# Loads split over two queues, and another order of rounding, copies and attention in a Perceiver layer

## The edit

ScalarE's queue issues the loads of x and of one quarter of the key weights (part 1 of xw_k), and SyncE's issues the rest. ScalarE runs a one-element Square ahead of its first wait for weights. GpSimd rounds piece 2 alone; VectorE rounds the other five, and the steps of the pieces stand in other places of its list. A weight scale is the maximum of two values, the block's top and a constant set once, instead of a multiply and a maximum; the factor 6 goes into later constants, so sixth_x goes too. watch_q is split into top_q(0), top_q(1) and join_q, which stand later. TensorE's list has attend_a(0, ...) ahead of scores_a(1) and turn_weights(1, 2), loses two warm-up products of the down stage, and has down(1, 0) ahead of bound_heads. ScalarE's copies, squares and exponentials are reordered; square_ctx(0) stands between copy_v(0) and exp(1), and square_w(3) behind copy_o(0). The hunk of the path for all keys, where sixth_x is dropped too, is left out.

```diff
--- before.py
+++ after.py
@@ -26,6 +26,9 @@
 GRID_BASE = 1.5 * 2.0 ** 22
 GRID_SLOPE = (0.14 * 2.0 ** 22) ** 0.5
 BELOW_ONE = 1.0 - 2.0 ** -24
+TOP = 6.0
+UNITS = TOP * BELOW_ONE
+LEAST = 1e-12
 
 
 class Steps:
@@ -69,7 +72,7 @@
     HT = P // SD
     KC = -(-SK // P)
     KR = SK - (KC - 1) * P
-    POOL_PIECES = (0, 3)
+    POOL_PIECES = (2,)
     WK_PARTS = 4
     CTX_PARTS = 4
     SLAB = B * SK * D // P
@@ -136,7 +139,8 @@
         fh_scale, fh_inv = (sb(n, [P, T, FB]) for n in ("fh_scale", "fh_inv"))
         f_hqT = kT
         f_out = sb("f_out", [P, T, D])
-        w_amax, w_scale, w_inv = (sb(n, [P, NPIECE, FB]) for n in ("w_amax", "w_scale", "w_inv"))
+        w_amax = sb("w_amax", [P, NPIECE, FB, 2])
+        w_scale, w_inv = (sb(n, [P, NPIECE, FB]) for n in ("w_scale", "w_inv"))
 
         b_wk = guT[:].rearrange("p k n -> p (k n)")[:, 0:KD * XI].rearrange("p (k n) -> p k n", k=KD)
         b_sum = sb("b_sum", [P, H])
@@ -351,9 +355,8 @@
 
                 sp.dma_start(flat(keysT[:]), keys_T).then_inc(l_keys, 16)
                 load_wk(0)
-                sp.dma_start(x0[:], x.rearrange("(t p) d -> p t d", p=P)).then_inc(l_x, 16)
-                for part in range(1, WK_PARTS):
-                    load_wk(part)
+                load_wk(2)
+                load_wk(3)
                 load_gu(0)
                 sp.dma_start(flat(wq[:]), xw_q.rearrange("p k n -> p (k n)")).then_inc(l_wq, 16)
                 sp.dma_start(flat(wv[:]), xw_v.rearrange("p k n -> p (k n)")).then_inc(l_wv, 16)
@@ -508,23 +511,22 @@
                 root(0, 1, 1)
                 masks_and_zeros()
                 bound_weights()
-                round_w(0)
                 quantise(0)
                 quantise(1)
-                round_w(3)
+                round_w(2)
                 quantise(2)
                 quantise(3)
                 root(1, 0, 0)
-                square_top_q()
                 root(1, 1, 1)
+                quantise(4)
+                quantise(5)
                 residual(0)
                 residual(1)
-                quantise(4)
-                quantise(5)
                 root(2, 0, 0)
                 root(2, 1, 1)
                 round_h(0, 0)
                 round_h(0, 1)
+                square_top_q()
                 scale_back_h(1)
                 all_keys_if_needed(pool)
 
@@ -870,23 +872,23 @@
                 project_av(0)
                 scores_a(0)
                 project_aqk(1)
+                project_av(1)
                 turn_weights(0, 1)
-                project_av(1)
-                turn_weights(1, 2)
-                scores_a(1)
                 attend_a(0, 0)
                 attend_a(0, 1)
+                scores_a(1)
+                turn_weights(1, 2)
+                turn_ao(0)
                 turn_weights(2, 3)
-                turn_ao(0)
+                project_ay(0)
                 turn_weights(3, 4)
-                project_ay(0)
                 attend_a(1, 0)
-                turn_weights(4, 5)
                 attend_a(1, 1)
-                turn_weights(5, 7)
+                turn_weights(4, 6)
                 turn_ao(1)
-                turn_weights(7, 9)
+                turn_weights(6, 8)
                 project_ay(1)
+                turn_weights(8, 9)
                 turn_fx(0)
                 turn_weights(9, 10)
                 gate(0, 0)
@@ -904,10 +906,9 @@
                 turn_fh(0, 1)
                 down(0, 1)
                 turn_fh(1, 0)
-                warm_down(1, 2)
                 turn_fh(1, 1)
+                down(1, 0)
                 bound_heads()
-                down(1, 0)
                 down(1, 1)
                 bound_tops()
 
@@ -1023,6 +1024,10 @@
                     act.wait_ge(s_fxt, n + 1)
                     copy(f_xqT[:, n % T], turned(own(n % T, 1)[:, 0:D])).then_inc(s_fxc, 1)
 
+                def load_square():
+                    act.wait_ge(s_ident, 1)
+                    activation(silu_of_one[:], ident[:, 0:1], ACT.Square)
+
                 def load_silu():
 
                     act.wait_ge(s_masks, 1)
@@ -1032,7 +1037,7 @@
                     act.wait_ge(s_fg, 2 * n + i + 1)
                     if n == 0 and i == 0:
                         act.wait_ge(s_wq, NPIECE)
-                    activation(f_act[:, n % T, HALF[i]], gate_of(n % T, i), ACT.Silu).then_inc(s_fact, 1)
+                    activation(f_act[:, n % T, HALF[i]], gate_of(n % T, i), ACT.Silu, scale=TOP ** -2).then_inc(s_fact, 1)
 
                 def square_h(n, i):
                     act.wait_ge(s_fhs, 2 * n + i + 1)
@@ -1097,6 +1102,9 @@
                                 stage(n, i)
                 step.count_on(s_act)
 
+                act.dma_start(wk[:, 1, 0:XI // 2], xw_k[:, 1, 0:XI // 2]).then_inc(l_wk[1], 16)
+                act.dma_start(x0[:], x.rearrange("(t p) d -> p t d", p=P)).then_inc(l_x, 16)
+                load_square()
                 square_wk()
                 copy_xn(0)
                 copy_k(0)
@@ -1107,41 +1115,41 @@
                 copy_q(0)
                 copy_q(1)
                 exp(0)
+                square_w(2)
                 copy_v(0)
-                square_w(2)
+                square_ctx(0)
                 exp(1)
+                copy_o(0)
                 square_w(3)
-                square_ctx(0)
-                copy_o(0)
+                copy_v(1)
                 square_ctx(1)
-                copy_v(1)
                 copy_o(1)
+                square_w(4)
                 square_ctx(2)
                 copy_axn(0)
+                square_w(5)
                 spread_ak(0)
                 copy_aq(0)
                 copy_axn(1)
                 copy_av(0)
-                square_w(4)
-                square_w(5)
                 exp_a(0, 0)
                 exp_a(0, 1)
                 spread_ak(1)
                 copy_aq(1)
-                square_ctx(3)
                 copy_weights(0, 1)
                 copy_av(1)
-                copy_weights(1, 3)
+                copy_weights(1, 2)
                 copy_ao(0)
-                copy_weights(3, 4)
+                copy_weights(2, 3)
                 exp_a(1, 0)
                 exp_a(1, 1)
+                copy_weights(3, 4)
                 load_silu()
-                copy_weights(4, 7)
+                copy_weights(4, 6)
                 copy_ao(1)
-                copy_weights(7, 9)
-                copy_weights(9, 10)
+                copy_weights(6, 10)
                 copy_fx(0)
+                square_ctx(3)
                 silu(0, 0)
                 copy_fx(1)
                 silu(0, 1)
@@ -1149,10 +1157,10 @@
                 silu(1, 0)
                 square_h(0, 1)
                 silu(1, 1)
+                square_h(1, 0)
                 copy_fh(0, 0)
-                square_h(1, 0)
+                square_h(1, 1)
                 copy_fh(0, 1)
-                square_h(1, 1)
                 copy_fh(1, 0)
                 copy_fh(1, 1)
 
@@ -1183,12 +1191,12 @@
                         dve.wait_ge(l_gu[i // (WP // 2)], 16)
                     if i == WP:
                         dve.wait_ge(l_dn, 16)
-                    link(("w", i), ve.tensor_reduce(w_amax[:, i, :], blocks(piece[i]), AX_X, ALU.max,
+                    link(("w", i), ve.tensor_reduce(w_amax[:, i, :, 0:1], blocks(piece[i]), AX_X, ALU.max,
                                                     apply_absolute_value=True))
 
                 def scale_w(i):
                     after(("w", i))
-                    link(("w", i), ve.tensor_scalar(w_scale[:, i, :], w_amax[:, i, :], 1.0 / 6.0, 1e-12, ALU.mult, ALU.max))
+                    link(("w", i), ve.tensor_reduce(w_scale[:, i, :], w_amax[:, i], AX_X, ALU.max))
 
                 def invert_w(i):
                     after(("w", i))
@@ -1198,7 +1206,7 @@
                     after(("w", i))
                     if i >= 2:
                         dve.wait_ge(s_wq, i - 1)
-                    ve.scalar_tensor_tensor(out=blocks(w_xn[:, i % 2, :]), in0=blocks(piece[i]), scalar=BELOW_ONE,
+                    ve.scalar_tensor_tensor(out=blocks(w_xn[:, i % 2, :]), in0=blocks(piece[i]), scalar=UNITS,
                                             in1=spread(w_inv[:, i, :], FB), op0=ALU.mult, op1=ALU.mult).then_inc(s_ws, 1)
 
                 def less(square, a):
@@ -1244,11 +1252,12 @@
                     after(("p", t))
                     ve.transpose(pT[:, t], pr[:, t]).then_inc(s_pt, 1)
 
-                def watch_q():
-
-                    dve.wait_ge(s_qc, 2 * T)
-                    for t in range(T):
-                        step(ve.tensor_reduce(b_q[:, t, :], qT[:, t], AX_X, ALU.max, apply_absolute_value=True))
+                def top_q(t):
+
+                    dve.wait_ge(s_qc, 2 * t + 2)
+                    step(ve.tensor_reduce(b_q[:, t, :], qT[:, t], AX_X, ALU.max, apply_absolute_value=True))
+
+                def join_q():
                     step.sync()
```

(64 more changed lines are left out.)

## The computation

```python
x = x + xattn(layernorm(x), ctx, ctx)   # 16 heads of 64, causal: 32 queries meet the first 32 of 257 keys
x = x + attn(layernorm(x))              # 16 heads of 16, causal, with bias bo
x = x + ffn(layernorm(x))
# every ffn operand (x, w_gate, w_up, h, w_down) is first rounded in blocks of 16:
scale = max(max(abs(xb)) / 6.0, 1e-12)
q = GRID[searchsorted(MID, abs(xb / scale))] * sign(xb) * scale   # GRID 0 .5 1 1.5 2 3 4 6
h = silu(xq @ gate_q.T) * (xq @ up_q.T); out = hq @ down_q.T      # 256 -> 704 -> 256
```

## The kernel as it stood

| | us |
|---|---|
| median of 3 runs | 100.21 (99.56 to 101.6) |
| the profiled execution, slowest core | 100.33 |
| its span in the trace (core 6) | 98.6 |
| busy: TensorE / VectorE / ScalarE / GpSimd | 80.1 / 68.2 / 43.6 / 39.4 |
| chain that ended last: VectorE / TensorE / DMA | 38% / 23% / 10% of the span |

### Profiler output for the unedited kernel

The page is one execution under the profiler, slowest core; times in us unless marked ns, Lnnn a source line. Parts: engine busy times, 40 slices in busy tenths (PEclk is TensorE's granted clock), DMA queues, the critical chain, the costliest instruction groups (busy, mean ns, idle before and its releaser), DMA issues.

```text
span 98.6 us, 2830 instructions; the slowest of 8 cores (93.4 to 98.6 us)
## 1 busy us (share of the span) xinstructions
PE 80.1 (81%) x1210; PEld 61.2 (62%) x1210; DVE 68.2 (69%) x142; ACT 43.6 (44%) x84; POOL 39.4 (40%) x59
## 2 busy tenths in 40 slices
PE   0199769899897199969996879898985999997990
PEld 0199669798773153728883759675863565574760
DVE  0018005995799771599998778997999999976503
ACT  0000069649130004996710477979782126533400
POOL 3007753999997000087912340532202003983000
PEclk9999999999999958999999999999999999999999
DMA  2799799998076039087460000000000000000101
GB/s 32 223 264 96 127 302 356 330 306 342 25 177 257 0 63 366 10 222 251 179 239 22 0 7 0 0 7 0 7 3 0 7 0 0 0 0 0 53 0 53
DMA packets 3025, 10.66 MB, mean 108 GB/s; under 512 B 320, under 2 KB 960, under 8 KB 2496
## 3 DMA queue, kind: packets, MB, share of 16 engines
q1 hardware_dynamic: 3008, 10.43, 35.1%
HBM read 10.17 MB, written 0.26 MB: 106 GB/s over the span
## 4 chain that ended last, share of the span: by engine, by line
DVE 38%; PE 23%; DMA 10%; issue 9%; ACT 9%; SPq 5%; POOL 4%; POOLq 0%
DMA gu_raw<-w_gu 10%; DVE f_h L1206 8%; PE bank L744 6%; PE bank L582 5%; DVE w_amax L1186 3%; PE bank L600 3%; SPq L328 2%; DVE w_scale L1191 2%; DVE b_q L1251 2%; ACT f_hg L959 2%; PE bank L549 2%; PE bank L734 2%; DVE f_xn L1206 2%; SPq L354 2%; ACT f_hg L954 2%
## 5 line engine op out<-in xcount | busy, mean ns | idle before, releaser
L422 POOL TENSOR_TENSOR f_h<-f_hg,f_h 128x704 f32<-128x704 f32 (+2 forms) x4 | 6.0, 1492 | 17.5 <-ACT f_hg L954 17.5
L394 POOL TENSOR_TENSOR ln_rstd<-ln_ve,neg_half 128x1 f32<-128x1 f32 x6 | 3.4, 566 | 19.7 <-DVE ln_ve L270 19.6
L1206 DVE SCALAR_TENSOR_TENSOR f_h<-f_hg,f_h 128x704 f32<-128x704 f32 x8 | 10.0, 1250 | 1.2 <-ACT f_hg L959 1.1
L716 PE MATMUL bank<-guT,f_xqT 128*128 128x384 f32 (+1 forms) x32 | 9.9, 463 | 0.7 <-ACT f_xqT L1024 0.7
L582 PE MATMUL bank<-xwv,keysT 128*128 128x512 f32 x16 | 8.9, 692 | 0.0
L716 PEld LDWEIGHTS bank<-guT,f_xqT 128*128 128x128 f32 x32 | 5.9, 190 | 4.1 <-ACT f_xqT L1024 1.0
L626 PE MATMUL bank<-xwo,oT 128*128 128x256 f32 x32 | 7.4, 385 | 0.9 <-ACT oT L949 0.9
L549 PE MATMUL bank<-xnT,xwq 128*128 128x128 f32 x64 | 7.7, 278 | 0.4 <-DMA xwq<-xw_q 0.4
L765 PE MATMUL bank<-ident 128*128 128x128 f32 x20 | 4.1, 370 | 4.7 <-issue 4.7
L549 PEld LDWEIGHTS bank<-xnT,xwq 128*128 128x128 f32 x64 | 7.3, 192 | 0.7 <-DMA xwq<-xw_q 0.7
L266 DVE BATCH_NORM_STATS2 ln_stats<-x 128x6 f32<-128x256 f32 x6 | 2.6, 425 | 7.2 <-DMA x<-x 7.0
(11 more groups left out here) (144 smaller groups left out, 185.9 us busy)
## 6 DMA issues: line engine op xcount, KB each, us to landing
slab<-ctx_rows SPq DMA_DIRECT2D x4, 514.0 KB, 4.4
gu_raw<-w_gu SPq DMA_DIRECT2D x2, 704.0 KB, 12.3
xwk<-xw_k SPq DMA_DIRECT2D x4, 256.0 KB, 4.7
xwq<-xw_q SPq DMA_DIRECT2D x1, 1024.0 KB, 12.4
xwv<-xw_v SPq DMA_DIRECT2D x1, 1024.0 KB, 12.8
xwo<-xw_o SPq DMA_DIRECT2D x1, 1024.0 KB, 5.4
sw<-sw_all SPq DMA_DIRECT2D x1, 1024.0 KB, 8.7
dn_raw<-w_dn SPq DMA_DIRECT2D x1, 704.0 KB, 15.4
```

What stands on the lines that cost most here:

```text
L422: step(g.tensor_tensor(a, base, a, ALU.subtract))
L716: last = mm(to, f_xqT[:, n % T, k, :], guT[:, k, cols], start=(k == 0), stop=(k == KD - 1))
L1206: return ve.scalar_tensor_tensor(out=a, in0=square, scalar=GRID_BASE, in1=a, op0=ALU.add, op1=ALU.subtract)
```

## On the chip

Slower: a run takes 7.1% more time than it did.

| | us, median (range) |
|---|---|
| before | 100.91 (99.56 to 102.12), 10 runs |
| after | 107.69 (107.04 to 110.34), 10 runs |
| ratio after / before | 1.0715, 95% interval 1.0662 to 1.0767 |
| span of the slowest core, before / after | 98.6 / 106.4 |

The median of the unchanged kernel moved between 98.81 and 100.91 us from one set of runs to the next; differences between sets are known to about 1 to 2 us.

The account below looks back on a forecast made before the run. VectorE's list was taken to bound the kernel from about 43 us on. Gains of 2.4 + 1.5 + 0.5 + 0.4 less 0.9 lost made 3.9 us, so 96.3 us, between 94.4 and 98.6.

Parts of the forecast that it names:

- the earlier loads: Start through the query projection: loads landing earlier, together with the cheaper scales, give some 0.5 us.
- cheaper scales: Weight scales through the query projection (1.36 us for 44 columns before): with the earlier loads, some 0.5 us gained.
- A second residual add 2.4 us earlier: First attention's end: 1.5 us from VectorE's lateness plus 0.9 us from TensorE's wait for the oT copy.
- 1.5 us for moving two rounding passes ahead of the second attention's scores: VectorE's 2.53 us pair ahead of a_o moves into the wait before those scores, gaining about 1.5 us.
- 0.4 us for the dropped multiply: Dropping sixth_x, the multiply by a sixth, gives 0.4 us.
- 0.9 us lost in the tail: top_q(1) and join_q enter the tail; net of what the dropped warm-up products give back, 0.9 us lost.
- VectorE works without a gap up to its last rescale: Tail: VectorE has no idle time until its last rescale at 91.21 us, so added b_q steps cost time.
- The rival named as strongest: TensorE's full list and exp(1) take the gains, b_q steps add 1.5 us: 100.7 us; within 2% had chance 0.16.

## Looking back

### Why the prediction was wrong

The forecast was 96.3 us and faster; measured were 107.69 us against 100.91 us, slower by 7.2% (ratio 1.0715). The main cause is the move of x and one quarter of the key weights (part 1) from SyncE's queue to ScalarE's: on the slowest core x landed 17.6 us later than before and part 1 at 19.2 us, and TensorE stood still for want of them. With these two loads put back alone the changed kernel took 98.57 us, and with these two moved alone the old kernel took 111.08 us, against 99.58 us of the kernel before beside both.

**The failed step: "the earlier loads" as a gain.** The sum put the loads and cheaper scales together at 0.5 us gained. I took it that taking two issues from SyncE makes everything land earlier. They landed later: x at 24.6 us and not at 7.0 us, part 1 of the key weights at 19.2 us, while before all four quarters were there by 13.12 us. TensorE needs both before it can do nearly anything, and it waited 9.75 us for the one and 2.98 us more for the normalised x. Three things add up. First, ScalarE issues its first load at 3.40 us, where SyncE starts at 0.96 us, and that issue takes 3.63 us, so x leaves at 7.07 us instead of 1.88 us. Second, by then SyncE has issued about 3 MB in larger rows, and ScalarE's queue moves its first packet only at 10 to 11 us. Third, from then on the queues take turns packet for packet, 104 against 104 packets in 20 to 22 us, 5.1 KB each on the one side and 1.1 KB on the other. With SyncE's large loads held back until x was there, x landed at 12.0 us (11.3 to 14.0 us over the cores, against 23.6 to 25.8 us) and the kernel took 101.34 us: of the 17.6 us that x was late, 12.6 us are the competition with the large rows, and 5.0 us the late and long issue. The trace of before could have warned: its DMA engines were busy for 75% or more of the first 15 us on every core, so a load had little to gain by another queue and a place to lose. The same page of the Trainium skill, "DMA: Bandwidth & Descriptors", says in the section "Issuing engines are not separate DMA queues" that all issuing engines' loads run on the same DMA engines and interleave; this trace agrees, with 76.5% of the engines' time for the one queue and 23.4% for the other in those 2 us.

The other half of that 0.5 us, the cheaper scales ahead of the query projection, may be there: with the two loads put back the first scores began at 21.1 to 24.1 us (median 23.1) over the cores, against 22.2 to 25.6 us (24.1) before. The cores scatter more than the difference.

**A late start cost more than waiting.** On the core with 9.75 and 2.98 us of idle time the granted clock was 0.58 from 26 to 34 us (the lower of TensorE's levels, 1.2 GHz, for most of it), although TensorE was busy for 7.34 of these 8 us. The second key projection took 6.40 us there and 3.74 us before. This hit six of the eight cores (4.8 to 6.4 us); two had 3.74 us in spite of waits of 9 and 12 us.

**Why 14.4 us became 7.8 us in the span.** On the slowest cores the first scores of tile 0 began at 24.53 us before and at 38.95 us after, 14.42 us later. From there to the second residual add (where x of tile 1 takes up the first attention) it took 29.86 us before and 22.76 us after, so 7.10 us came back. Two things give them, a stop that goes and the new orders of work, and the share of each depends on the way it is measured. Before, TensorE stood still for 2.1 to 2.9 us inside the second scores on five of eight cores and then ran its matmuls at a lower clock. With late loads no core did, in the changed kernel or in the old one. With the two loads put back in the changed kernel the stop was there on five of eight cores (2.4 to 3.5 us), and the stretch took 28.72 us on the slowest core: counted so, 5.96 us are the missing stop and its clock and 1.14 us the orders. With the two loads alone moved in the old kernel, the stretch took 27.78 us on the slowest core although no core had the stop, since TensorE waited for the oT copy (2.38 us on this core, 2.1 to 4.1 us over all) and on six of the eight cores ran at a granted clock of 0.62 to 0.91 after it (53 to 62 us): counted so, the late loads give back 2.08 us and the orders 5.02 us. So the orders gain most when the loads are late. With the two loads put back and the down weights issued later, the stop in the second scores was gone on all eight cores and the kernel took 96.05 us, against 98.81 us of the kernel before. That is near the forecast 96.3 us, but by a step that the forecast did not have.

**A second residual add 2.4 us earlier, 1.5 us of it by a VectorE that is no longer late and 0.9 us by the oT copy that TensorE no longer waits for: right, where it can be seen.** In the changed kernel TensorE has no such wait, and the add waits for TensorE alone. On cores without the stop, first scores to second residual add took 24.8 to 25.4 us before and 22.3 to 22.9 us with the two loads put back, 2.5 us less. On cores with it the medians are 29.4 and 27.8 us, 1.6 us less. The slowest core sets the time and had the stop in both profiles, which a forecast from one core's rows didn't price; this is why the changed kernel with its loads put back gained only 1.0 us, within the scatter, though its undisturbed cores ended at 88.9 to 91.4 us instead of 93.4 to 94.7 us.

**1.5 us for moving two rounding passes ahead of the second attention's scores: not there. 0.4 us for the dropped multiply: right.** From the second residual add to the second residual add of the self-attention (74.41 us before, 81.39 us after) it took 20.02 us before and 19.68 us after, so 0.34 us for both together. The multiply is dropped once in this stretch and once behind it. Between the two self-attention residual adds, where no weight is rounded, the step from one to the other took 5.47 us before and 5.27 us after, and from the last add to the first gated product of the feed-forward part 5.06 and 4.85 us: 0.2 us each time. That leaves 0.14 us for the moved passes, which did not fit into the wait. Three passes took 3.68 us, beside GpSimd's own work, and VectorE reached the maxima of the scores only at 68.18 us, 1.3 us after TensorE had them ready at 66.84 us; before, it was there 0.1 us after TensorE.

**0.9 us lost in the tail: about right.** The b_q maximum took 1.21 us between two halves of the feed-forward part, and from that residual add to the last result add it took 22.50 us instead of 21.68 us, 0.8 us more, with the 0.2 us of the second dropped multiply already taken off; without that it is 1.0 us. That VectorE works without a gap up to its last rescale was not quite so: it waited 0.52 and 0.70 us for ScalarE there.

**The rival named as strongest** (TensorE too full, tail longer, 100.7 us) was the wrong one. It had no term for the loads at all.

### What to carry to other kernels

Before a small load moves to a second queue, look whether the DMA engines are idle at that moment. If they are busy, a first-needed load is best issued first on the queue that starts first, since the two queues here shared turns and not bytes, and the long rows won. A first load with short rows needs the large ones behind it to be held or to be put behind it in the same queue. And when a kernel on eight cores is judged, compare all cores: a stop that hits five of eight sets the time and hides the gain on the rest (here from 93.6 to 89.7 us, medians of the three cores without it).

### What the runs showed of the hardware

- The first issue on ScalarE's queue (256 KB) took 2.4 to 7.6 us over the runs, mostly while SyncE's queue was being filled. SyncE's own took 0.4 to 2.9 us on the slowest core before.
- Two queues with work moved about equal numbers of packets and not of bytes (104 and 104 packets, 0.53 and 0.11 MB in 2 us).
- TensorE stopped inside a run of small matmuls for 1.3 to 3.5 us with nothing to wait for that the profile shows. The trace has a queue that carries only instructions, 11 packets with 0.18 MB, 16 KB each. With the two moved loads put back, one of its packets moved at 22 to 23 us on core 4, with the stop, and at 19 to 20 us on core 2, without it; the line is the same for both:

```profile
q8 instruction: 1, 0.02, 5.5%
```

- The time alone doesn't separate the cores, since core 7, without the stop, had it at 22 to 23 us as well. The distance to the first scores does. Take the first such packet after 14 us, and count from the start of the microsecond in which it moved: on the 18 cores with the stop, in four of the eight profiles, the first scores began at most 1.7 us after it; on the other 46 they began 1.7 us or more after it (2.0 to 4.7 us with the down weights issued later, 4.4 us or more in the changed kernel). On core 4 the DMA engines' share was 0.85 to 1.05 in each of the four us ahead of the packet, while weight rows moved, and 0.14 in the stop itself.
- The page "Runtime: NRT & Kernel Launch" of the Trainium skill, section "Instruction fetch mechanics", tells of such 16 KiB blocks of 256 instructions, and calls the cost of crossing from one to the next mostly hidden. If the late packet is the cause of the stop, it was not hidden on five of eight cores here. That it is the cause is argued from these times and from the run with the down weights later; which packet belongs to which engine the trace doesn't show.
- After such a stop the granted clock was 0.59 for 7 us on one core, and the eight matmuls behind it took 6.11 us and not 3.70 us, so a stop of 3.48 us cost at least 2.4 us more after it had ended.
